# 39 matmuls of the identity, whose result nothing reads, in three holes of TensorE's first slots

### What is the reference?

```python
def reference(x, ...):
    h = tok_ref(x, ...)                                  # Haar, three levels, bands weighted, Haar back
    h = h + attn_ref(layernorm(h), Wq, Wk, Wv, Wo)       # 16 heads of 16 features, causal
    h = h + ffn_ref(layernorm(h), wf, uf, bf, wi, ...)
    return h

def tok_ref(x, ...):
    for _ in range(3):
        cur, h, v, d = dwt2(cur)
    rec = cur * sigmoid(cur.reshape(B, -1) @ Wa + ba)[:, :, None]
    for (h, v, d), (Wd, bd) in zip(reversed(details), det_params):
        w = softmax(stack([h, v, d]).reshape(B, -1) @ Wd + bd)
        rec = idwt2(rec, h * w[:, 0], v * w[:, 1], d * w[:, 2])
    return rec

def attn_ref(x, Wq, Wk, Wv, Wo):
    q, k, v = x @ Wq.T, x @ Wk.T, x @ Wv.T               # split into heads
    attn = softmax(where(causal, q @ k.T / sqrt(16), -inf))
    return (attn @ v) @ Wo.T

def ffn_ref(x, ...):
    def step(c, xt):
        ft = sigmoid(xt @ wf.T + c @ uf.T + bf)
        it = sigmoid(xt @ wi.T + c @ ui.T + bi)
        gt = tanh(xt @ wc.T + c @ uc.T + bc)
        return ft * c + it * gt, None
    c_final, _ = scan(step, c0, x)                       # over the 16 images
    return tanh(x @ wo.T + c_final @ uo.T + bo)
```

### What was edited?

A helper `keep_busy(count)` issues `count` matmuls of the bf16 identity with 512 columns of the identity, each with start and stop set, into the PSUM tile `pv`, which the first PV step overwrites later. Twelve are issued when the Haar transform of the first pair of images is done (`tok_step`), five when the statistics of the first layer norm are done (`mv_done`), eight between SUM.0 and S1_0.0 (`WARM_8.0`), and fourteen between S1_11.0 and MT.1 (`WARM_14.0`). Nothing else changes; the rest of `PE_FIRST` is only wrapped at other places.

```diff
-PE_FIRST = """XT1.0 Q.0 K.0 QR_1.0 QR_2.0 KR_1.0 KR_2.0 V.0 SUM.0 S1_0.0 S1_1.0 XT1.1 S1_2.0 S1_3.0 Q.1 S1_4.0 S1_5.0 K.1
-    S1_6.0 QR_1.1 S1_7.0 KR_1.1 S1_8.0 KR_2.1 S1_9.0 S1_10.0 QR_2.1 S1_11.0 MT.1 V.1 S1_0.1 S1_1.1 S1_2.1
...
+PE_FIRST = """XT1.0 Q.0 K.0 QR_1.0 QR_2.0 KR_1.0 KR_2.0 V.0 SUM.0 WARM_8.0 S1_0.0 S1_1.0 XT1.1 S1_2.0 S1_3.0 Q.1 S1_4.0
+    S1_5.0 K.1 S1_6.0 QR_1.1 S1_7.0 KR_1.1 S1_8.0 KR_2.1 S1_9.0 S1_10.0 QR_2.1 S1_11.0 WARM_14.0 MT.1 V.1
...
             pe.wait_ge(dots_done, DOTS)
             tok_sum_matmul(pe)
 
+            def keep_busy(count):
+
+                for _ in range(count):
+                    pe.matmul(pv[:, :, :].rearrange("p a (h t) -> p (a h) t", h=2), ident_b[:, :],
+                              ident_b[:, :].unsqueeze(1).to_broadcast([P, 4, P]), start=True, stop=True)
+
+            pe.wait_ge(tok_step, TOK_STEPS)
+            keep_busy(12)
+            pe.wait_ge(mv_done[0], 1)
+            keep_busy(5)
+
...
+                elif name == "WARM":
+                    keep_busy(n)
                 elif name in ("QR", "KR"):
```

More of the change, by code:

```diff
@@ L76 @@
 PV_GROUPS = 4
-PE_FIRST = """XT1.0 Q.0 K.0 QR_1.0 QR_2.0 KR_1.0 KR_2.0 V.0 SUM.0 S1_0.0 S1_1.0 XT1.1 S1_2.0 S1_3.0 Q.1 S1_4.0 S1_5.0 K.1
-    S1_6.0 QR_1.1 S1_7.0 KR_1.1 S1_8.0 KR_2.1 S1_9.0 S1_10.0 QR_2.1 S1_11.0 MT.1 V.1 S1_0.1 S1_1.1 S1_2.1
[L92 to L98, removed]
+PE_FIRST = """XT1.0 Q.0 K.0 QR_1.0 QR_2.0 KR_1.0 KR_2.0 V.0 SUM.0 WARM_8.0 S1_0.0 S1_1.0 XT1.1 S1_2.0 S1_3.0 Q.1 S1_4.0
+    S1_5.0 K.1 S1_6.0 QR_1.1 S1_7.0 KR_1.1 S1_8.0 KR_2.1 S1_9.0 S1_10.0 QR_2.1 S1_11.0 WARM_14.0 MT.1 V.1
+    S1_0.1 S1_1.1 S1_2.1 S2_0.1 S1_3.1 S2_1.1 S2_2.1 S1_4.1 S2_3.1 S2_4.1 S1_5.1 S1_6.1 S2_5.1 S2_6.1 S1_7.1
+    PV_0.1 S2_7.1 PV_1.1 S2_8.1 S1_8.1 S2_9.1 S1_9.1 S1_10.1 S2_10.1 S1_11.1 S2_11.1 PV_2.1 XT1.2 PV_3.1 MT.2
+    Q.2 K.2 QR_1.2 S2_0.2 QR_2.2 S2_1.2 KR_1.2 S2_2.2 WO.2 KR_2.2 S2_3.2 V.2 S2_4.2 S2_5.2 S2_6.2 PV_0.2
+    S1_0.2 S1_1.2 S2_7.2 PV_1.2 S1_2.2 S2_8.2 S2_9.2 XT2.2 S1_3.2 S2_10.2 SUM.2 S1_4.2 F.2 S1_5.2 S1_6.2 I.2
+    S1_7.2 S1_8.2 S1_9.2 X.2 S2_11.2 S1_10.2 S1_11.2 XT1.3 PV_2.2 PV_3.2 MT.3 Q.3 K.3 QR_1.3 S2_0.3 KR_1.3
+    G.2 KR_2.3 S2_1.3 S2_2.3 QR_2.3 WO.3 S2_3.3 V.3 S2_4.3 S2_5.3 S1_0.3 S1_1.3 S2_6.3 PV_0.3 S2_7.3 XT2.3
+    PV_1.3 S2_8.3 S2_9.3 S1_2.3 S1_3.3 F.3""".split()
 PE_ORDER = """S1_4' I' S1_5' S2_10' S1_6' S2_11' X' S1_7' S1_8' PV_2' S1_9' XT1 S1_10' S1_11' PV_3' Q K QR_1 MT KR_1 G'
```

### What does the profiler show before the change?

The page is one execution under the profiler, slowest core; times in us unless marked ns, Lnnn a source line. Parts: engine busy times, 40 slices in busy tenths (PEclk is TensorE's granted clock), DMA queues, the critical chain, the costliest instruction groups (busy, mean ns, idle before and its releaser), DMA issues.

```text
span 570.6 us, 12428 instructions
## 1 busy us (share of the span) xinstructions
PE 484.8 (85%) x4472; PEld 402.4 (71%) x4472; DVE 435.7 (76%) x1587; ACT 314.4 (55%) x659; POOL 288.1 (50%) x484
## 2 busy tenths in 40 slices
PE   0068787999999999999999999999999999999850
PEld 0055555878787877788687878788778887787750
DVE  6756689777978788887878798878788676866366
ACT  0433366475655756474747566565547475655353
POOL 7354579766356635755475736562574140323022
PEclk9997599999989999999899999999899999999995
DMA  7542403061404432160506150524015041210029
GB/s 274 171 115 67 107 29 100 2 165 40 133 2 103 103 79 54 40 167 7 126 1 150 57 130 3 123 66 103 11 40 113 14 100 41 73 40 1 1 35 260
DMA packets 46989, 46.28 MB, mean 81 GB/s; under 512 B 5328, under 2 KB 45392, under 8 KB 46672
## 3 DMA queue, kind: packets, MB, share of 16 engines
q1 hardware_dynamic: 37808, 37.37, 24.2%
q10 hardware_dynamic: 7488, 6.56, 4.7%
q0 software_dynamic: 1632, 1.57, 1.8%
HBM read 9.56 MB, written 6.29 MB: 28 GB/s over the span
## 4 chain that ended last, share of the span: by engine, by line
PE 61%; DVE 17%; ACT 5%; issue 5%; POOL 4%; DMA 4%; SPq 3%; DVEq 0%; ACTq 0%
PE stage L1077 36%; PE s L1194 6%; PE pv L1239 6%; PE s L1220 4%; PE s L1191 3%; SPq L594 3%; PE stage L1071 3%; DMA q_stack<-q_parts 2%; POOL ln L549 2%; ACT xn L562 2%; DVE xo L1042 2%; DVE row_max L975 2%; DVE hidden L927 1%; PE stage L1060 1%; DMA tok_x<-x_in 1%
## 5 line engine op out<-in xcount | busy, mean ns | idle before, releaser
L711 POOL TENSOR_SCALAR_AFFINE_SELECT probs<-probs 128x256 f32<-128x256 f32 (+1 forms) x192 | 100.1, 530 | 151.1 <-ACT probs L839 148.6
L839 ACT ACTIVATE probs<-s 128x512 f32<-128x512 f32 x192 | 107.6, 598 | 29.9 <-PE s L1220 27.4
L975 DVE TENSOR_REDUCE row_max<-s 128x2 f32<-128x512 f32 x128 | 83.9, 685 | 40.9 <-PE s L1194 40.7
L1077 PE MATMUL stage<-xt_hi,w_hi 128*128 128x256 f32 x314 | 97.0, 309 | 4.3 <-DVE xt_lo L957 2.1
L1077 PE MATMUL stage<-xt_hi,w_lo 128*128 128x256 f32 x314 | 90.0, 287 | 0.0
L1077 PE MATMUL stage<-xt_lo,w_hi 128*128 128x256 f32 x314 | 89.8, 286 | 0.0
L1194 PE MATMUL s<-k_stack,q_stack 96*128 96x256 bf16 (+1 forms) x512 | 76.2, 256 | 8.4 <-DMA q_stack<-q_parts 3.7
L801 ACT ACTIVATE gate<-stage,gate_b 128x256 f32<-128x256 f32 x90 | 37.7, 471 | 71.3 <-PE stage L1077 71.3
L983 DVE CUSTOM_DVE_ANT_0 s<-s,mask_qk 128x128 f32<-128x128 f32 x256 | 65.6, 322 | 7.0 <-issue 7.0
L1220 PE MATMUL s<-q_stack,k_stack 98*128 98x256 bf16 (+1 forms) x512 | 67.6, 255 | 1.4 <-ACT probs L839 1.0
L1077 PEld LDWEIGHTS stage<-xt_hi,w_hi 128*128 128x128 f32 x314 | 61.6, 196 | 8.7 <-issue 5.3
(11 more groups left out here) (152 smaller groups left out, 1175.9 us busy)
## 6 DMA issues: line engine op xcount, KB each, us to landing
q_stack<-q_parts SPq DMA_DIRECT2D x96, 128.0 KB, 3.3
k_stack<-k_parts SPq DMA_DIRECT2D x48, 128.0 KB, 3.3
k_stack<-k_parts ACTq DMA_DIRECT2D x48, 128.0 KB, 3.2
tok_x<-x_in SPq DMA_DIRECT2D x8, 512.0 KB, 3.3
hidden<-tok_x SPq DMA_DIRECT2D x60, 64.0 KB, 2.1
out<-xo SPq DMA_DIRECT2D x10, 256.0 KB, 4.7
out<-hidden SPq DMA_DIRECT2D x8, 256.0 KB, 3.0
xo<-weights_in SPq DMA_DIRECT2D x1, 1792.0 KB, 13.3
```

The lines of the kernel that those rows point to most:

```text
L711: pool.affine_select(out=own_keys, in_=own_keys, compare_op=ALU.is_ge, fill=0.0, base=0, pattern=[[0, heads], [1, P]], channel_multiplier= ...
L839: act.activation(probs[:, n % PROB_RING, :], s2[:, n % 2, :], ACT.Exp, scale=SCALE)\
L975: dve.tensor_reduce(row_max[:, 1, 2 * n - 8:2 * n - 6], s1[:, n % S1_RING, :].rearrange("p (h k) -> p h k", h=2), AX_X, ALU.max)\
L1077: last = pe.matmul(dst, lhs, rhs, start=(clear and n == 0), stop=(n == len(terms) - 1), skip_group_check=not clear)
```

### How fast was the old version?

| | |
|---|---|
| time, median of 3 runs | 569.57 us (568.07 to 569.68) |
| profiled execution: its own time, its span | 572.36 us, 570.6 us |
| busy share of the span: TensorE matmul (PE), VectorE (DVE), ScalarE (ACT), GpSimd (POOL) | 85%, 76%, 55%, 50% |
| mean granted TensorE clock, as a share of full speed | 0.958 |
| chain that ended last, share of the span | PE 61%, DVE 17%, ACT 5%, issue 5%, POOL 4%, DMA 4% |

### What was predicted before the run?

TensorE at half clock was taken to set the pace in two stretches: 2.0 + 4.6 = 6.6 us, plus 0.5 us from earlier keys, less about 1.6 us, leaves 5.5 us. Predicted 564.0 us, range 560.0 to 569.0 us.

### Did it help?

About level: a run takes 0.42% less time than it did.

The changed kernel takes 566.82 us (median of 22 runs, 563.77 to 570.44) against 569.5 us for the kernel before (22 runs beside it, 566.59 to 573.1). The ratio is 0.9958, with a 95% interval of 0.9940 to 0.9976: faster by 2.7 us, where 5.5 us had been forecast. The profiled execution of the changed kernel is 565.22 us with a span of 563.5 us, that is 7.1 us less than the profiled span of before, and the difference of the medians is 2.7 us. So the two traces say something true about two executions and too much about the kernels; most of what follows is about that.

The account below looks back on a forecast made before the run.

Parts of the forecast that it names:

- Half of the busy time of both low stretches is to be had, 6.6 us, less 1.6 us for the other engines: TensorE at 45 to 50 and 60 to 70 us: clock kept saves 2.0 + 4.6 us; VectorE and ScalarE limits take off 1.6.
- taking the clock as kept once the holes are filled: After TensorE's holes of 14.78, 2.38 and 3.25 us: added matmuls hold full clock, where it had been granted 0.50.
- TensorE as the pace of the first low stretch: 45 to 50 us: TensorE, busy 4.05 us, sets the pace; VectorE waits 1.30 us for scores ahead of three maxima.
- the third hole: TensorE's 3.25 us of idleness ahead of the transposes of the maxima, to be filled by the fourteen matmuls.
- Fourteen take 2.9 us of the 3.25 us hole: Ahead of the transposes of the maxima: fourteen added matmuls fit at full clock, with 0.3 us to spare.
- The second stretch: 60 to 70 us, TensorE busy 9.11 us at clock 0.50, VectorE only 5.19 us: 4.6 us to be had.
- Nothing beyond 0.5 us from an earlier stack of keys: After the first hole: low clock's excess mostly hides behind the second pair's transform, so only 0.5 us is counted.
- a hole of 2.38 us: TensorE's second hole, ahead of the scores of image 0: eight matmuls take 1.7 us at full clock, 0.7 us to spare.

### Why was the prediction right about the side and wrong about the size?

Forecast were 564.0 us, 5.5 us less than before. Measured were 566.82 us against 569.5 us, 2.7 us less (ratio 0.9958, 0.9940 to 0.9976).

**The main cause.** The kernel is faster because TensorE spends less time at 1.2 GHz. It is only half as much faster as forecast because the forecast took one execution for all. Its low clock was read from an execution of before of 572.36 us, 2.9 us above that kernel's median of 569.5 us. And the changed kernel doesn't keep 2.4 GHz as well in every execution, so its median lies 1.6 us above the 565.22 us of its profiled one. These two differences are what separates the 7.1 us between the two profiled executions from the 2.7 us between the medians.

That the gain is one of the clock is seen in many executions. The median granted clock is 0.970 over 22 executions of the changed kernel and 0.965 over 35 of the kernel before, in another comparison. With the two levels that makes 2 x (1 - 0.970) x 565.1 = 33.9 us of low clock against 2 x (1 - 0.965) x 567.1 = 39.7 us, 5.8 us less. At the same granted clock the two kernels take nearly the same: straight lines through clock and span give 566.6 us (changed) and 567.0 us (before) at 0.965, and 565.2 and 565.4 us at 0.970. So nearly all of the gain goes with the clock. Between the two profiled executions, at 0.977 and 0.958, it is 26 against 48 us, 22 us less, and their spans differ by 7.1 us instead of 2.7.

The Trainium skill, TensorE: Matmul & The Clock Gate, section "What's actually happening", says that the same kernel warms up after different numbers of slow matmuls from run to run. The traces here agree: the seventeen matmuls ahead of the first layer norm's transposes took 5.63 us in one execution of the changed kernel and 6.48 us in another.

**"Half of the busy time of both low stretches is to be had, 6.6 us, less 1.6 us for the other engines": right for two traces, wrong as a median.** In the two profiled executions image 2, the third, starts 5.39 us earlier (73.42 against 78.81 us), and the lead goes unshortened to the end. The step that failed is taking the clock as kept once the holes are filled, on top of low clock that had been read from one slow execution. A second trace of the changed kernel, with a span of 565.7 us close to the median of 565.1 us, had low clock from the projections of image 0 on, through the eight added matmuls, which took 3.57 us instead of 1.7 us and put the scores behind them off by 1.05 us. It reached image 2 at 75.28 us instead of 73.42 us, and lost 1.5 us more in a dip behind: from image 0 to the transposes for the recurrence that follow those of image 2 it took 65.89 us against 62.46 us in the first trace and 67.77 us in the trace of before. That leaves 1.9 us of the 5.3 us. With twelve more matmuls in the hole ahead of the eight the kernel took 565.61 us (ratio 0.9948, 0.9924 to 0.9971), no step clear of the noise beyond the 0.9958 of the change.

**TensorE as the pace of the first low stretch, shown by a wait of VectorE of 1.30 us for scores: the row is not from that stretch.** The wait ends at 53.45 us, behind the stretch of 45 to 50 us, and in the stretch itself VectorE was busy for 4.63 of 5.00 us, more than TensorE with 4.05. The 2.0 us forecast for it came all the same in the two profiled executions: from the transposes of image 1 to the last scores of image 0, the last step ahead of the third hole, the changed kernel took 9.87 us (44.86 to 54.73 us) and the kernel before 12.03 us (44.45 to 56.48 us).

**"Fourteen take 2.9 us of the 3.25 us hole": the hole did not stay.** With the scores earlier it was only 1.73 us, as the changed kernel without the fourteen showed, and the fourteen put the transposes of the maxima off by 1.26 us (58.07 instead of 56.81 us). They then saved 2.22 us of the stretch behind them, 0.96 us net. As the only added matmuls they gained nothing that could be timed (568.10 us, ratio 0.9992, 0.9971 to 1.0014), and with the other two groups alone the kernel took 567.25 us (0.9971, 0.9946 to 0.9995).

**The price of low clock was the smaller error.** The second stretch was put at 4.6 us for half of its busy time, and 1.6 us were taken off for the other engines. Measured from the transposes of the maxima to image 2, the stretch took 15.35 us at full clock, about 17.6 us at a granted clock of 0.73 in three kernels, and 18.70 us at 0.67 in the kernel before: 12.3 us of low clock cost 3.35 us, about 0.27 us each, where at full clock TensorE is busy for 11.85 of the 15.35 us. In the later slots, where TensorE is busy throughout, a dip of 3.4 us costs 1.6 us, near to half.

**"Nothing beyond 0.5 us from an earlier stack of keys": not even that.** The seventeen brought the stack of keys forward by about 1.5 us, more than was counted: its loads end by 41.5 us instead of 43.0 us. But the scores of image 0 started at 44.00 us in both traces, since the small matmul for the next pair of images came at 41.28 us (41.26 us before), with the eight behind it, sized for a hole of 2.38 us that had mostly closed. In the trace with twelve more matmuls the eight ran at full clock, 1.89 us, and the scores started at 43.14 us.

**Was the trace of before a bad one?** By its time, yes: all three traces of that kernel have spans of 570.4 to 570.6 us at a granted clock of 0.958, and of 35 other executions, with a median span of 567.1 us, three reached 570.3 us and eight had 0.958, the lowest among them. How much of that lies in the first slots is not settled. Started some 3 to 4 us later, the same program took 47.9, 49.0 and 51.0 us from image 0 to image 2, against 50.2 us in its traces. So the low clock of the first slots changes with the start of the program, but the trace was only about 0.7 us above the mean of these four.

**What stays open.** No unshifted execution of before at a higher clock was traced, so it isn't settled which slots hold the 2.9 us by which its profiled execution was slow. The eight were not left out alone, so what they cost is an estimate. Nor is it settled why four of the five traces with added matmuls have a dip between image 2 and the transposes for the recurrence behind it, at 1.5 to 2 us each, and none of the six without them.

### What carries over to other kernels?

Before summing what a warm clock is worth, look at the granted clock of many executions and not only at the one with a trace: here one pair of traces differed by 7.1 us and the medians by 2.7 us. A gain read from the rows of one execution belongs to that execution's time: 572.36 us less the forecast 5.5 us is 566.9 us, next to the measured median of 566.82 us, though by luck, as it leaves out that the clock was not always kept. Matmuls that keep TensorE busy are steps in its order like any others, so size them for the hole as it will be after the gain, and for half clock too: fourteen in a hole that shrank cost 1.26 us, and eight that met the low clock cost 1.05 us. Price low clock by the stretch it lies in, here 0.27 us per us where TensorE had idle time left at full clock and nearly 0.5 us where it is busy throughout.

### What did the runs show of the hardware that had not been expected?

The hole ahead of the transposes of the maxima was largely not made by the clock. VectorE's two small operations there, on 32 columns, took 1.20 us each in the trace of before:

```profile
57.63 1.20 DVE L918 TENSOR_SCALAR neg_max_parts<-row_max 128x32 bf16<-128x32 f32 x1
58.87 1.20 DVE L921 SCALAR_TENSOR_TENSOR neg_max_parts<-row_max,neg_max_parts 128x32 bf16<-128x32 f32 x1
```

At that time GpSimd ran two operations on 512 columns, of about 1.24 us each:

```profile
57.53 2.48 POOL L454 TENSOR_TENSOR tok_t<-tok_c 128x512 f32<-128x512 f32 x2
```

In the trace of the changed kernel they came earlier, beside GpSimd's operations on 128 columns:

```profile
55.88 0.49 DVE L918 TENSOR_SCALAR neg_max_parts<-row_max 128x32 bf16<-128x32 f32 x1
56.41 0.39 DVE L921 SCALAR_TENSOR_TENSOR neg_max_parts<-row_max,neg_max_parts 128x32 bf16<-128x32 f32 x1
```

```profile
55.88 0.86 POOL L454 TENSOR_TENSOR tok_t<-tok_c 128x128 f32<-128x128 f32 x2
```

and with the fourteen alone they fell just ahead of the next long one:

```profile
57.19 0.18 DVE L918 TENSOR_SCALAR neg_max_parts<-row_max 128x32 bf16<-128x32 f32 x1
57.41 0.19 DVE L921 SCALAR_TENSOR_TENSOR neg_max_parts<-row_max,neg_max_parts 128x32 bf16<-128x32 f32 x1
```

```profile
57.41 2.54 POOL L454 TENSOR_TENSOR tok_t<-tok_c 128x512 f32<-128x512 f32 x2
```

So each waited for the GpSimd operation that was under way: in all eleven traces, whichever of the two took more than 0.2 us ended about 0.05 us behind the end of one, by GpSimd's rows of two halved. The two operations took 2.4 us in the trace of before and 0.9 us in that of the changed kernel, 1.5 us less that came from arriving earlier; the fourteen, sized for the hole of the kernel before, took 1.26 us of it back. The Trainium skill, SBUF — State Buffer, section "Who interferes with whom", says that VectorE and GpSimd share a pair of ports, that a VectorE operation with two SBUF inputs contends with GpSimd's reads, that a `tensor_scalar` can contend too, in a mode that uses both ports, and that whichever starts first holds the pair to its end. The first of the two operations is a `tensor_scalar`, the second has two inputs. Their ends in the trace of before, 58.83 and 60.07 us against 58.77 and 60.01 us by GpSimd's row halved, agree; which mode the first one ran in, no trace shows.
